# Expert rows scattered batch by batch into one region per expert, with a third of the expert tiles placed in the drain of the attention

**Profile.** The page is one execution under the profiler, slowest core; times in us unless marked ns, Lnnn a source line. Parts: engine busy times, 40 slices in busy tenths (PEclk is TensorE's granted clock), DMA queues, the critical chain, the costliest instruction groups (busy, mean ns, idle before and its releaser), DMA issues. The chain is left out here.

```text
span 347.3 us, 6884 instructions
## 1 busy us (share of the span) xinstructions
PE 278.0 (80%) x2281; PEld 204.7 (59%) x2281; DVE 227.8 (66%) x573; ACT 184.8 (53%) x406; POOL 180.6 (52%) x269
## 2 busy tenths in 40 slices
PE   3568799999998999999854056999999999999300
PEld 2134354555554555555433036999999999999200
DVE  5657978888888799887437894455555555554074
ACT  7432486757675766667710104556665555555150
POOL 4130245455655475657650125577777777775221
PEclk9999999999999999999985555999999999999855
DMA  3942332554646372300000001011111121112282
GB/s 93 175 70 60 71 100 52 165 141 131 194 133 189 75 232 68 105 1 19 15 14 19 0 0 40 23 48 51 50 47 46 50 53 46 47 46 40 71 225 92
DMA packets 36243, 26.89 MB, mean 77 GB/s; under 512 B 4088, under 2 KB 31752, under 8 KB 36208
## 3 DMA queue, kind: packets, MB, share of 16 engines
q1 hardware_dynamic: 32368, 20.48, 21.6%
q0 software_dynamic: 2496, 5.12, 5.7%
q10 hardware_dynamic: 1344, 0.86, 1.4%
HBM read 15.41 MB, written 4.67 MB: 58 GB/s over the span
## 5 line engine op out<-in xcount | busy, mean ns | idle before, releaser
L819 DVE TENSOR_REDUCE negm<-psA 128x4 f32<-128x1024 f32 x64 | 78.2, 1223 | 14.4 <-PE psA L1141 13.3
L428 ACT ACTIVATE probs<-psB 128x512 f32<-128x512 f32 x128 | 71.1, 594 | 21.5 <-PE psB L1163 21.1
L589 POOL TENSOR_SCALAR_AFFINE_SELECT probs<-probs 128x512 f32<-128x512 f32 x64 | 39.1, 634 | 42.2 <-ACT probs L428 42.2
L700 POOL DMA_INDIRECT y_d<-kd,sca_idx x39 | 45.3, 1162 | 22.9 <-ACT kd L497 22.9
L1297 PE MATMUL psA<-kd,probs 128*128 128x128 f32 x416 | 53.2, 284 | 0.0
L1297 PEld LDWEIGHTS psA<-kd,probs 128*128 128x128 f32 x416 | 51.2, 201 | 0.0
L1138 PE MATMUL psA<-kd,qs 96*128 96x512 bf16 x128 | 47.7, 396 | 1.9 <-DVE negm L819 1.5
L695 POOL DMA_INDIRECT kd<-h_d,gat_idx x39 | 38.2, 979 | 18.5 <-PE psO L1289 9.8
L1163 PE MATMUL psB<-qs,kd 98*128 98x256 bf16 x256 | 45.1, 273 | 1.5 <-ACT probs L428 1.0
L1307 PE MATMUL psM<-probs,kd 128*128 128x128 f32 x312 | 41.3, 276 | 0.4 <-ACT kd L497 0.4
L1307 PEld LDWEIGHTS psM<-probs,kd 128*128 128x128 f32 x312 | 37.9, 192 | 0.6 <-DVE kd L1030 0.6
(11 more groups left out here) (185 smaller groups left out, 403.1 us busy)
## 6 DMA issues: line engine op xcount, KB each, us to landing
w_sb<-in_L_ffn_experts_w_dram SPq DMA_DIRECT2D x12, 512.0 KB, 4.8
kd<-parts SPq DMA_DIRECT2D x96, 32.0 KB
qs<-parts SPq DMA_DIRECT2D x42, 64.0 KB
mod_sb<-mod_d SPq DMA_DIRECT2D x8, 320.0 KB, 5.2
probs<-y_d SPq DMA_DIRECT2D x8, 256.0 KB, 4.8
h_d<-h SPq DMA_DIRECT2D x8, 128.0 KB, 1.9
out_dram<-probs SPq DMA_DIRECT2D x4, 256.0 KB, 2.3
x_sb<-in_L_attn_x_dram SPq DMA_DIRECT2D x1, 640.0 KB, 9.5
```

What stands on the lines that cost most here:

```text
L428: nc.scalar.activation(probs[:, kt, n % PRING], psB[:, kt, :].rearrange("p (h q) -> p h q", h=H2), ACT.Exp).then_inc(s["exped"], 1)
L589: nc.gpsimd.affine_select(out=u, in_=u, compare_op=ALU.is_ge, fill=0.0, base=0, pattern=[[0, 2 * H2], [-sign, P]], channel_multiplier=sign ...
L700: pool.indirect_dma_start(y_d, bass.IndirectOffsetOnAxis(ap=sca_idx[:, n:n + 1], axis=0), ys[:, r], None).then_inc(scattered[r], 16)
L819: nc.vector.tensor_reduce(negm[:, b % 2, :, :, j], psA[:, n % 2].rearrange("p q (h k) -> p q h k", h=H2), AX.X, ALU.max, negate=True).then ...
```

**Old kernel.**

| what | before |
|---|---|
| time, median of 3 runs | 348.28 us (347.64 to 349.47) |
| time of the profiled execution | 349.11 us |
| span of the profiled execution | 347.3 us |
| PE, TensorE matmul, busy | 278.0 us (80%) |
| DVE, VectorE, busy | 227.8 us (66%) |
| ACT, ScalarE, busy | 184.8 us (53%) |
| POOL, GpSimd, busy | 180.6 us (52%) |
| GpSimd on one indirect scatter (mean) | 1162 ns |

**Reference program.**

```python
router_logits = jnp.einsum('bsh,he->bse', x, gate)
routing_weights, selected = jax.lax.top_k(router_logits, 2)
routing_weights = jax.nn.softmax(routing_weights, axis=-1)
tok_w = jnp.einsum('bsk,bske->bse', routing_weights, onehot(selected))
g = jnp.einsum('bsh,ehi->ebsi', x, experts_w1)     # i = 512
u = jnp.einsum('bsh,ehi->ebsi', x, experts_w3)
eo = jnp.einsum('ebsi,eih->ebsh', jax.nn.silu(g) * u, experts_w2)
out = jnp.einsum('ebsh,bse->bsh', eo, tok_w)
# then x + gb * out, gb one row of 128 per batch
```

**Change tried.** Each expert gets a region of 2176 rows in DRAM (`xs_d`). A row has 130 words: 128 channels, the number of the row of `y_d` that it goes to, and its weight. The regions are first filled with blank rows (17 stores of 8 x 128 rows and one of 7 x 128), which point to dump rows. Each batch's ranks, destinations and weights are worked out when its logits are there, and GpSimd scatters its 512 rows with four indirect DMAs. After five batches a first list of 13 tiles is made from the counts so far (`early_list`), the other 26 follow from the counts of all (`late_list`). The steps of the attention loop after step 8 are gone: what they did for the last three batches is placed by hand among the first nine tiles. A tile's rows are loaded by a plain DMA from `xs_d`, w2 of its expert by a plain DMA from DRAM, and only w1 and w3 are copied on chip. ScalarE multiplies by the row's weight as it copies a result out of PSUM, so that the end only adds the two results; `y_d` is laid out so that a partition's 16 token rows are neighbours.

```diff
+    XRING = 5
+    PAYRING = 3
+    W = C + 2
+    EB = 5
+    NEARLY = -(-(TOPK * L * EB - E * (P - 1)) // P)
+    NLATE = NTILE - NEARLY
+    NDUMMY = E - 1
+    CAP = NTOK + P
+    XROWS = E * CAP + NDUMMY * P
...
         mod_d = nc.dram_tensor("mod_d", [B, 5 * P], F32, kind="Internal").ap()
-        h2_d = nc.dram_tensor("h2_d", [B * L, C], F32, kind="Internal").ap()
-
-        y_d = nc.dram_tensor("y_d", [TOPK * NTOK + NTILE * P, C], F32, kind="Internal").ap()
+        xs_d = nc.dram_tensor("xs_d", [XROWS, W], F32, kind="Internal").ap()
+        y_d = nc.dram_tensor("y_d", [TOPK * NTOK + (E + NDUMMY) * P, C], F32, kind="Internal").ap()
...
-        psG, psU = (psA[:, 0, 0, :], psA[:, 1, 0, :], psB[:, 0, :]), (psA[:, 0, 1, :], psA[:, 1, 1, :], psB[:, 1, :])
-        psX, psY = psO[:, 0, 0:P], psM[:, 0:C]
-        psR = psB[:, 1, :]
+        psG, psU = (psA[:, 0, 0, :], psA[:, 1, 0, :]), (psA[:, 0, 1, :], psA[:, 1, 1, :])
+        psX, psY = psB[:, 0, 0:P], psB[:, 1, 0:C]
...
                     sp.dma_start(w_sb[:, e:e + 2], w[e:e + 2].rearrange("e c i -> c e i")).then_inc(s["moe_w"], 16)
-                sp.dma_start(w2_sb[:, e:e + 2].rearrange("p e k c -> p (e k) c"),
-                             w2[e:e + 2].rearrange("e (k p) c -> p (e k) c", p=P)).then_inc(s["moe_w"], 16)
-
...
-            for step in range(-AHEAD, B + 4):
+            def fill_blanks(q):
+
+                if q == 0:
+                    sp.wait_ge(s["blank_ready"], 2)
+                    sp.dma_start(xs_d[E * CAP:XROWS].rearrange("(n p) w -> p n w", p=P), blank[:, E:]).then_inc(s["blanked"], 16)
+                sp.dma_start(xs_d[0:E * CAP].rearrange("(e q p) w -> q p e w", e=E, p=P)[q], blank[:, 0:E]).then_inc(s["blanked"], 16)
+
+            def copy_h2(b):
+
+                sp.wait_ge(s["h2_ready"], b + 1)
+                sp.dma_start(pay[:, b % PAYRING, 1, :, 0:C], pay[:, b % PAYRING, 0, :, 0:C]).then_inc(h2_copied[b % PAYRING], 16)
+
+            def load_w2(n):
+
+                if n >= TRING:
+                    sp.wait_ge(s["y_ps"], n - TRING + 1)
+                e = sp.value_load(tile_e[0:1, bass.ds(n, 1)], min_val=0, max_val=E - 1)
+                sp.dma_start(w2_t[:, n % TRING].rearrange("p (k c) -> p k c", c=C),
+                             w2[bass.ds(e, 1)].rearrange("e (k p) c -> p (e k) c", p=P)).then_inc(w2_in[n % TRING], 16)
+
+            def load_xs(n):
+
+                if n >= XRING:
+                    sp.wait_ge(scattered[(n - XRING) % TRING], 16 * ((n - XRING) // TRING + 1))
+                row = sp.value_load(tile_row[0:1, bass.ds(n, 1)], min_val=0, max_val=XROWS - P)
+                sp.dma_start(xs[:, n % XRING], xs_d[bass.ds(row, P), :]).then_inc(xs_in[n % XRING], 16)
+
+            for step in range(-AHEAD, B + 1):
                 if step == 0:
                     store_mod_rows()
                 if RING <= step + AHEAD - 1 < B:
@@ -321,17 +346,39 @@
                     load_experts(2 * (step - 2))
                 if 0 <= step < B:
                     broadcast_mod_rows(step)
+                if step >= 0:
+                    for q in range(4 * step, min(4 * step + 4, CAP // P)):
+                        fill_blanks(q)
                 if 0 <= step - 3 < B:
-                    a = step - 3
-                    sp.wait_ge(s["h2_ready"], a + 1)
-                    sp.dma_start(h2_d.rearrange("(b t p) c -> b p t c", t=2, p=P)[a], h2[:, a % 2]).then_inc(s[f"h2_stored{a % 2}"], 16)
-            for i in range(2):
-                sp.wait_ge(s[f"h2_stored{i}"], 16 * (B // 2))
+                    copy_h2(step - 3)
+
+            sp.wait_ge(s["list_ready"], 2)
+            sp.wait_ge(s["scoresB"], 2 * NPAIR * B)
+            for n in range(TRING):
+                load_w2(n)
+            for done, count in xs_put_by(EB):
+                sp.wait_ge(done, count)
+            for n in range(XRING):
+                load_xs(n)
+            copy_h2(B - 2)
+            for n in range(NTILE):
+                if n + TRING < NTILE:
+                    if n + TRING == NEARLY:
+                        sp.wait_ge(s["list_ready"], 4)
+                    load_w2(n + TRING)
+                if n + XRING < NTILE:
+                    if n + XRING == NEARLY:
+                        sp.wait_ge(s["list_ready"], 4)
+                        for done, count in xs_put_by(B):
+                            sp.wait_ge(done, count)
+                    load_xs(n + XRING)
+                if n == 2:
+                    copy_h2(B - 1)
 
             for r in range(TRING):
                 sp.wait_ge(scattered[r], 16 * (NTILE // TRING))
             n = NT // 4
-            y_t = y_d[0:TOPK * NTOK].rearrange("(k t p) c -> p k t c", k=TOPK, p=P)
+            y_t = y_d[0:TOPK * NTOK].rearrange("(k p t) c -> p k t c", k=TOPK, p=P)
             for i in range(4):
                 for k in range(TOPK):
...
-            for step in range(-AHEAD, B + 4):
+            def weights_exp(b):
+                tt = slice(2 * b, 2 * b + 2)
+                act.wait_ge(s["wt_steps"], b + 1)
+                nc.scalar.activation(wts[:, 1, tt], wts[:, 0, tt], ACT.Exp).then_inc(s["wt_exp"], 1)
+
+            for step in range(-AHEAD, B + 1):
                 has = lambda b: 0 <= b < B
                 for j in range(NPAIR):
                     if j == 0 and has(step - 4):
                         h2T_copy(step - 4)
+                    if j == 0 and has(step - 5):
+                        weights_exp(step - 5)
+                    if j == 3 and step == B:
+                        weights_exp(4)
...
             def y_copy(n, r, turn):
                 act.wait_ge(s["y_ps"], n + 1)
                 if not first(turn):
                     act.wait_ge(scattered[r], 16 * turn)
-                nc.scalar.copy(ys[:, r], psY).then_inc(s["y_ready"], 1)
+                act.activation(ys[:, r], psY, ACT.Copy, scale=xs[:, n % XRING, C + 1:C + 2]).then_inc(s["y_ready"], 1)
 
             def w3_copy(n, r):
+                if n >= TRING:
+                    act.wait_ge(s["u_ps"], n - TRING + 1)
...
+                if n == 0:
+                    aT_copy(B - 1)
+                    weights_exp(B - 3)
+                if n == 1:
+                    h2T_copy(B - 2)
+                if n == 4:
+                    h2T_copy(B - 1)
+                    weights_exp(B - 2)
+                if n == 7:
+                    weights_exp(B - 1)
+                y_copy(n, n % TRING, n // TRING)
...
+            def put_rows(b):
+
+                r = b % PAYRING
+                pool.wait_ge(s["dest_ready"], 3 * b + 3)
+                if b == 0:
+                    pool.wait_ge(s["blanked"], 16 * (CAP // P + 1))
+                for k in range(TOPK):
+                    if k == 1:
+                        pool.wait_ge(h2_copied[r], 16 * (b // PAYRING + 1))
+                    for t in range(2):
+                        pool.indirect_dma_start(xs_d, bass.IndirectOffsetOnAxis(ap=dest[:, b, k, t:t + 1], axis=0),
+                                                pay[:, r, k, t], None).then_inc(xs_put[r], 16)
+
...
+                    if j == 0 and 0 <= step - 6 <= B - 6:
+                        put_rows(step - 6)
+                    if j == 2 and step == B:
+                        put_rows(3)
+                    if j == 6 and step == B:
+                        put_rows(4)
...
-            def gather(n):
-                r = n % TRING
-                pool.indirect_dma_start(xs[:, r], None, h2_d, bass.IndirectOffsetOnAxis(ap=gat_idx[:, n:n + 1], axis=0)).then_inc(gathered[r], 16)
-
             def scatter(n):
                 r = n % TRING
                 pool.wait_ge(s["y_ready"], n + 1)
-                pool.indirect_dma_start(y_d, bass.IndirectOffsetOnAxis(ap=sca_idx[:, n:n + 1], axis=0), ys[:, r], None).then_inc(scattered[r], 16)
...
+                pool.indirect_dma_start(y_d, bass.IndirectOffsetOnAxis(ap=xs[:, n % XRING, C:C + 1].bitcast(I32), axis=0), ys[:, r], None).then_inc(scattered[r], 16)
+
+            pad_term(B - 1)
+            x1_sum(B - 2)
+            ln2_rstd(B - 2)
+            h2_scale(B - 2)
+            h2_shift(B - 2)
             for n in range(NTILE):
-                if n + TRING + 1 < NTILE:
-                    pool.wait_ge(s["xsT_ps"], n + 1)
-                    gather(n + TRING + 1)
+                if n == 2:
+                    ln2_rstd(B - 1)
+                if n == 3:
+                    put_rows(B - 3)
+                if n == 6:
+                    put_rows(B - 2)
+                if n == 8:
+                    put_rows(B - 1)
                 scatter(n)
...
-            for step in range(-AHEAD, B + 4):
+            def mix(b):
+
+                tt, r = slice(2 * b, 2 * b + 2), b % PAYRING
+                dve.wait_ge(s["wt_exp"], b + 1)
+                nc.vector.tensor_scalar(wts[:, 2, tt], wts[:, 1, tt], 1.0, None, ALU.add).then_inc(s["mixed"], 1)
+                dve.wait_ge(s["mixed"], 2 * b + 1)
```

(285 more changed lines are left out.)

270 lines of the change are left out of this document (105 added, 165 removed).

**Outcome.** The kernel now needs 8.2% more time.

The changed kernel takes 379.08 us (median of 10 runs, 374.96 to 382.55) where the kernel before takes 348.96 us: a ratio of 1.082 (95% interval 1.078 to 1.086). The ratio leaves out four of the ten runs of the changed kernel, which were in a slow state. It is slower by 30 us. The span of the profiled execution grew from 347.3 to 378.0 us.

What follows compares the result with a forecast made beforehand. TensorE was taken to bound both ends of the touched stretch, with 35 us of little work between. From 348.3 us, minus 27 and 4, plus 7, 5, 3 and 1, came 333 us, range 316 to 350.

Steps and rivals of the forecast that it cites:

- The gain from the overlap: Between attention and tiles: tiles begin while the last three batches drain, first tile at about 185 us, 27 us gained.
- TensorE mostly hides the blank rows: 1 us: In the attention: DMA of the 9 MB of blank rows runs beside its own traffic, costing 1 us.
- The 31 us of DMA time: Blank rows, 9 MB at 115 GB/s for a share of 0.40: 31 us of all DMA engines.
- The scatters were charged only to the start of the tiles: Before the first tile: batch 4's rows need four scatters at about 1.07 us, plus 2.27 us landing, then loading.
- The cost inside the tile loop: In the tile loop: 7, 5 and 3 us given back for small products, stalls and tile 13's wait.
- 7 for the last batches' small products: In the tile loop: the last batches' transposes, projections, logits and ranks take about 7 us on TensorE.
- 5 for stalls by VectorE's order: In the first nine tiles: the drain's lists and ranks, added to VectorE's tile work, stall for 5 us.
- 3 for tile 13: In the tile loop: tile 13 must wait for batch 7's rows, 3 us.
- The forecast's own way to slower: In the tile loop: row buffers reloaded only after scatters land make tiles 3.5 us, not 2.87; loop 25 us longer, about 358 us.
- The end: At the kernel's end: each quarter's four VectorE multiply-adds, 2.15 us, become one add of about 0.70 us; about 4 us gained.

**Why the prediction was wrong.**

It forecast 333 us and a faster kernel; the changed kernel took 379.08 us beside 348.96. The main cause: the attention, which the forecast took as fixed, ends 49.6 us later, and the closed gap between its end and the first tile gives back only 30.5 us. The stores of blank rows hold it up by some 28 us and the scatters of rows by some 19. With the blank stores alone added, the kernel before took 376.8 us beside 348.77; with the scatters alone 367.68.

- **The gain from the overlap was right in size.** The forecast took the tiles to start 8 us after the attention's last values; it is 4.7 us, where it was 35.2. But it put that start at 185 us by taking the attention's end as fixed. It moved from 177.1 to 226.7 us. This is the step that failed, and the next points say which terms hid it.
- **"TensorE mostly hides the blank rows: 1 us" was wrong by 27 us.** The forecast set the time of the DMA engines against the time that TensorE needs. The stores also stand in SyncE's order ahead of the DMAs that move q and k to where TensorE multiplies the scores. Batch 3's moves were issued from 68.75 us instead of 52.6, and TensorE stood 10.29 us waiting for them. The small DMA of row maxima, issued from ScalarE, landed after 6.65 us beside the stores; products waited 5.7 us for such DMAs up to batch 4, and not at all before the change. The Trainium skill ("DMA: Bandwidth & Descriptors", section "Issuing engines are not separate DMA queues") says of DMAs that, whatever engine starts them, they run on the same 16 engines. These waits agree with it.
- **The 31 us of DMA time was too low, because it was priced by bytes.** The forecast took 115 GB/s at a share of 0.40 as the price of any byte. With the blank stores alone added to the kernel before, the packets of SyncE's queue took 58 us more of all 16 engines; in the changed kernel the same stretch of the attention moves 167 GB/s at a share of 0.84. Stored three rows at a time, with 6% more bytes, the rows cost the attention 2.9 us up to batch 4 instead of 25.5, and the kernel took 355.11 us.
- **The scatters were charged only to the start of the tiles.** The forecast counted four of them, at 1.07 us, ahead of the first tile, and none in the steps of the attention. GpSimd is not TensorE's bottleneck on average, 66 us busy in 114 before the change, but it masks the exponentials of each pair of heads before TensorE multiplies them with the values. Five batches' rows are put in the last three steps, three of them in the last one, at 1.26 us a scatter. Added alone they moved the attention's end by 19.9 us.
- **The cost inside the tile loop was about right.** The forecast added 15 us: 7 for the last batches' small products, 5 for stalls by VectorE's order, and 3 for tile 13, which needs batch 7's rows. Measured: 12.5 (124.6 us instead of 112.1). Its make-up is read from the trace alone. TensorE is busy 5.3 us longer and idle 7.4 us longer than before. The lower clock at the start is not part of it, since the first 32 products, 5.74 us now, took longer before:

```profile
212.32 6.42 PE L1297 MATMUL psA<-kd,probs 128*128 128x128 f32 x32
```

  Most of the idle time lies where the scatters of batches 5 to 7 stand in GpSimd's order, and the results of tiles wait for them. The last of these stretches in the chain of waits of the changed kernel:

```profile
272.38 0.96 POOL xs_d L700
...
273.65 2.23 DMA y_d<-qs
...
276.68 1.84 DMA qs<-xs_d
...
278.56 0.33 PE psB L1435
...
279.79 3.18 PE psA L1443 x16
...
284.21 1.79 PE psA L1443 x16
...
287.00 1.79 PE psA L1443 x16
```

  A result's scatter is issued late behind the rows of batch 7, its row buffer is reloaded late, and TensorE gets the next tile at 278.56 us. By count it is tile 13, and TensorE waits 3.08 us for it: the forecast's 3 us, at the place that it named. The 16 products after that wait take 3.18 us instead of 1.79. From there on tiles are 2.79 us apart. The 5 us for VectorE's order don't show: a product waits for VectorE once, for 1.3 us. That the sum came near is in part luck.
- **The forecast's own way to slower did not happen.** It was that reloading the row buffers stretches every tile to 3.5 us. TensorE waits for a reload at two tiles, 1.28 and 3.08 us, both times behind scatters of rows, and hardly ever after; past the drain tiles come every 2.79 us. The direction came true by another road.
- **The end gave 1 us and not 4.** The adds are 0.69 us a quarter, but the quarters' loads land 2 to 3 us apart, about as they did before. VectorE waits for the third until 368.27 us and needs 4.9 us more from there, since two of its instructions run slower beside GpSimd.

Left open: of the 11 us that the changed kernel's attention grew from batch 4's first exponential to batch 7's (61.2 us instead of 50.0), the scatters alone explain 6. The stores explain little of the rest: with regions of 768 rows, whose stores end much earlier, this stretch is still 59.7 us. Ranks, weights and copies batch by batch are also there and were not run by themselves. How much of the stores' cost lies in SyncE's order and how much in the shared DMA engines was not separated either. In the trace TensorE waits 14.2 us for the moves behind the stores and 5.7 us for the row maxima up to batch 4, so the moves weigh more; but they share the DMA engines too.

**What to carry to other kernels.**

An overlap is worth the gap that it closes minus what its preparation adds to the stage that it overlaps with, so price that preparation in the order of the queue and the engine that must issue it, and not by average free time. Ask for each added DMA which later transfer stands behind it in the same issuer's order, and for each added instruction of an engine with slack which wait of the critical engine passes through it. A fill is not priced by its bytes alone: here rows stored three in a run cost the attention 2.9 us up to batch 4, where single rows cost 25.5.

**What the runs showed of the hardware.**

Rows of 520 B are stored far below the rate of longer runs here. Two stretches of the attention in which mostly blank rows move, with some other traffic in both, first in the changed kernel with 520 B rows, then with the rows stored in runs of 1560 B (busy time of the engines with instruction counts, granted clock, DMA share, GB/s; the share can pass 1 over a short stretch):

```profile
57.00:68.00 11.00, 9.71 (x83) 5.32 (x84) 7.50 (x14) 8.09 (x17) 4.73 (x8) 1.00 1.21 194
```

```profile
49.00:53.00 4.00, 4.00 (x39) 1.94 (x36) 3.01 (x4) 3.38 (x7) 2.05 (x4) 1.00 1.12 321
```

The Trainium skill ("DMA: Bandwidth & Descriptors", section "Specifications") puts the smallest transfer at line rate at 512 B. These stores, at 194 GB/s against 321, do not bear that out, and the measurement decides. No other lengths were tried.

VectorE's multiply of 128x512 takes 0.69 us for the first three quarters of the end, but 1.63 us for the last, beside GpSimd's add. First GpSimd, then VectorE:

```profile
370.25 1.64 POOL L781 TENSOR_TENSOR probs<-probs,x_sb 128x512 f32<-128x512 f32 x1 [1.35 <-DVE probs L1195]
```

```profile
370.81 1.63 DVE L1195 TENSOR_TENSOR probs<-probs,mod_sb 128x512 f32<-128x512 f32 x1
```

It ends 0.55 us after GpSimd's add, so it may have run only when that was nearly done. GpSimd's add is longer too, 1.64 us where its other two took 1.26; it began while an add of VectorE ran, from 370.09 us for 0.68. The Trainium skill ("SBUF — State Buffer", section "Who interferes with whom") describes a port pair that VectorE, with two inputs from SBUF, and GpSimd, when it reads SBUF, hold one at a time. These rows agree with it.
